# A two-layer graph network in one program: dense steps moved between stages, look-ups three ahead, smaller first output groups

### Which function is being tuned?

```python
edge_index = jnp.stack([src, dst])
# L0: embedding, then two layers:  h = relu(bn(segment_sum(T[etype, src] * norm, dst) + h @ self_loop))
x = _layernorm(x + _L0_gnn_ref(x, ..., src, dst, edge_type_8))
# L1: h = sum over types of mean over edges (x[src]) @ W_r  + x @ root + bias1
#     then attention over each node's edges and itself (4 heads):
#     out = segment_sum(xl[s2] * softmax_by_node(leaky_relu(a_src[s2] + a_dst[d2])), d2) + gat_bias
x = _layernorm(x + _L1_gnn_ref(x, edge_index, edge_type_8, ...))
return x
```

### Which lines change?

Four things. (1) In layer 1, every sixth step instead of every third takes a second dense step. By the ranges in `schedule()` that takes 33 dense steps instead of 37 out of the layer's 28 steps, and leaves 35 instead of 31 for the items of the scores. (2) In the scores, from item 5 on, the odd sub-blocks' centering product goes to BK3 instead of BK7. (3) The look-ups run 3 groups ahead of the gathers of layer 1, not 6. (4) The final stage begins with groups of 1, 1 and 2 tiles (27 groups instead of 25). One sum in the attention gets a lower bound of 1e-30, as one instruction in the place of one.

```diff
--- before.py
+++ after.py
@@ -32,7 +32,8 @@
     LN_EPS, BN_EPS, SLOPE = 1e-5, 1e-3, 0.2
 
 
-    GRP = [[(t, min(4, T - t)) for t in range(0, T, 4)]] * 4
+    GRP = [[(t, min(4, T - t)) for t in range(0, T, 4)]] * 3
+    GRP.append([(0, 1), (1, 1), (2, 2)] + [(t, min(4, T - t)) for t in range(4, T, 4)])
     NG = [len(g) for g in GRP]
     FIRST = [sum(NG[:l]) for l in range(5)]
     J = (B, B, R)
@@ -199,7 +200,7 @@
         BK = [ctx.enter_context(nc.psum_tensor(f"BK{k}", [P, 512], f32)) for k in range(8)]
 
 
-        EARLY = 6
+        EARLY = 3
 
 
 
@@ -268,7 +269,7 @@
                 items.append(("scores", 3, g, rest[k[0]:k[1]]))
             return items
 
-        DENSE = {0: lambda s: 2 + int(s % 3 == 0), "relations": 0, "between": (0, 4, 2), 1: lambda s: 1 + int(s % 3 == 0), 2: lambda s: 0}
+        DENSE = {0: lambda s: 2 + int(s % 3 == 0), "relations": 0, "between": (0, 4, 2), 1: lambda s: 1 + int(s % 6 == 0), 2: lambda s: 0}
         ITEMS = schedule()
 
         def first_products(s):
@@ -282,8 +283,11 @@
             return 0 if l < 2 else min(max(s - 1, 0), NG[2]) if l == 2 else NG[2]
 
 
-        TURNS = {k - 2 for kind, l, i, steps in ITEMS for k in steps if l == 0 or (kind, l) == ("between", 1)}
-        OTHER_BANK = [q for q in sorted(TURNS) if q >= 0 and q % 2]
+
+        FIRST_TURNS = {k - 2 for kind, l, i, steps in ITEMS for k in steps if l == 0 or (kind, l) == ("between", 1)}
+        TURNS = FIRST_TURNS | {k - 2 for kind, l, i, steps in ITEMS for k in steps if kind == "scores" and i >= 5}
+        OTHER_BANK = [q for q in sorted(TURNS) if 0 <= q <= NSUB and q % 2]
+        FIRST_USES = [q for q in OTHER_BANK if q in FIRST_TURNS]
 
         def norm_bank(q):
             return BK[3] if q in OTHER_BANK else BK[7]
@@ -765,7 +769,7 @@
                 pe.wait_ge(srcT_ready, min(n + 2, NG[0]) if l == 0 else n + 1)
                 pe.wait_ge(rows_taken, n)
                 if l == 1 and g == 0:
-                    pe.wait_ge(z_ready, OTHER_BANK[-1] + 1)
+                    pe.wait_ge(z_ready, FIRST_USES[-1] + 1)
                 bank = BK[3] if l else BK[0]
                 if l != 2:
                     nc.tensor.matmul(bank[:, 0:c], ones3[:, :], bc_mid(b, w), start=True, stop=False)
@@ -1486,7 +1490,7 @@
                 o = FM[:, h * P:(h + 1) * P]
                 last = nc.vector.scalar_tensor_tensor(out=o, in0=ff[:, :], scalar=CO[:, h:h + 1], in1=o, op0=ALU.mult, op1=ALU.add)
             link(last)
-            link(nc.vector.tensor_tensor(FM, FM, SF, ALU.add))
+            link(nc.vector.scalar_tensor_tensor(out=FM, in0=FM, scalar=1.0e-30, in1=SF, op0=ALU.max, op1=ALU.add))
             link(nc.vector.reciprocal(FM, FM))
```

### What does the profiler show before the change?

How to read it: one execution, slowest core, us unless ns; L and a number is a source line. 1 busy time by engine, 2 the same in 40 slices (tenths; PEclk the granted TensorE clock), 3 DMA queues, 4 the chain that set the end, 5 groups by cost and what they waited for, 6 DMA issues and landing times. The chain is left out here.

```text
span 1414.6 us, 20348 instructions
## 1 busy us (share of the span) xinstructions
PE 1172.4 (83%) x5820; PEld 781.9 (55%) x5820; DVE 985.1 (70%) x2628; ACT 723.2 (51%) x1978; POOL 877.4 (62%) x811
## 2 busy tenths in 40 slices
PE   0499879999999599899999699999999688349770
PEld 0266646767667456556666455555556565238550
DVE  5877546666666469799998577666674787679760
ACT  0246656667768547677787722222223487314330
POOL 6778777777777787777730277750001777407775
PEclk9889989999999889999999899999999799559995
DMA  6387788878786446677774322221221232103321
GB/s 158 79 260 222 178 140 203 251 226 256 205 200 186 127 139 188 180 218 220 217 224 151 115 52 63 67 58 51 51 58 53 74 107 90 57 22 94 101 65 34
DMA packets 192228, 192.46 MB, mean 136 GB/s; under 512 B 30489, under 2 KB 153279, under 8 KB 191878
## 3 DMA queue, kind: packets, MB, share of 16 engines
q1 hardware_dynamic: 163406, 168.20, 41.5%
q0 software_dynamic: 25184, 21.18, 6.3%
q10 hardware_dynamic: 3528, 1.77, 0.6%
HBM read 142.58 MB, written 66.19 MB: 148 GB/s over the span
## 5 line engine op out<-in xcount | busy, mean ns | idle before, releaser
L557 POOL DMA_INDIRECT G<-l_d,slot_i x98 | 102.5, 1045 | 176.4 <-issue 176.4
L759 PE MATMUL BK<-CBM,V 128*128 128x512 f32 (+1 forms) x400 | 181.0, 596 | 0.5 <-DVE CBM L1276 0.5
L557 POOL DMA_INDIRECT G<-y_d,slot_i x98 | 114.2, 1165 | 105.8 <-issue 105.8
L751 PE MATMUL BK<-CBM,V 128*128 128x512 f32 (+1 forms) x400 | 172.3, 584 | 0.0
L1276 DVE TENSOR_TENSOR CBM<-CBM,EW 128x2048 f32<-128x2048 f32 (+1 forms) x50 | 112.4, 2248 | 69.8 <-ACT EW L962 69.6
L677 PEld LDWEIGHTS BK<-KC,pT 128*128 128x128 f32 x782 | 108.6, 201 | 75.2 <-issue 65.1
L618 POOL DMA_INDIRECT out<-CBM,lead_i x98 | 98.3, 1003 | 82.3 <-ACT CBM L1065 52.8
L1319 DVE TENSOR_TENSOR_SCAN EW<-FLG,EW,BK 128x512 f32<-128x512 uint8 x96 | 120.5, 1255 | 40.1 <-PE BK L751 25.5
L677 PE MATMUL BK<-KC,pT 128*128 128x129 f32 x782 | 117.2, 288 | 31.7 <-DVE Z L1253 31.4
L1295 DVE SCALAR_TENSOR_TENSOR CBM<-TYP,EW 128x512 f32<-128x512 uint8 (+1 forms) x200 | 122.9, 677 | 27.8 <-PE BK L751 26.9
L588 POOL DMA_INDIRECT slot_i<-sm_d,src_i x98 | 115.4, 1178 | 31.5 <-issue 29.6
(11 more groups left out here) (316 smaller groups left out, 2560.4 us busy)
## 6 DMA issues: line engine op xcount, KB each, us to landing
CBM<-cb_d SPq DMA_DIRECT2D x48, 1024.0 KB, 7.0
XB<-in_x SPq DMA_DIRECT2D x130, 192.0 KB
out<-Z SPq DMA_DIRECT2D x130, 192.0 KB, 2.0
xs_d<-G SPq DMA_DIRECT2D x24, 256.0 KB, 7.4
hT_d<-EW SPq DMA_DIRECT2D x24, 256.0 KB
h_d<-EW SPq DMA_DIRECT2D x24, 256.0 KB
EW<-hT_d SPq DMA_DIRECT2D x24, 256.0 KB, 4.1
EW<-xs_d SPq DMA_DIRECT2D x24, 256.0 KB, 7.2
```

The costliest lines, as they stand in the source:

```text
L557: g_.indirect_dma_start(out=to[:, t, :], out_offset=None, in_=table, in_offset=bass.IndirectOffsetOnAxis(ap=idx[:, t:t + 1], axis=0), boun ...
L751: last = nc.tensor.matmul(u, V[2][:, r * D:(r + 1) * D], TYPED[q % 3][:, r % B * 512:r % B * 512 + c], start=False, stop=(r == R - 1))
L759: last = nc.tensor.matmul(u, V[l][:, b * D:(b + 1) * D], cb[:, b, :], start=False, stop=(b == B - 1))
```

### How fast was the old version?

| | before |
|---|---|
| time, median of 3 runs | 1419.25 us (1418.69 to 1424.22) |
| the profiled execution's own time | 1416.34 us |
| its span | 1414.6 us |
| PE busy | 1172.4 us (83%) |
| DVE busy | 985.1 us (70%) |
| POOL busy | 877.4 us (62%), 811 instructions |
| ACT busy | 723.2 us (51%) |
| mean granted TensorE clock | 0.927 |

### Faster or slower?

The kernel now needs 1.4% less time.

The changed kernel takes 1400.44 us (median of 4 runs, 1398.35 to 1402.3) against 1418.97 us (1418.62 to 1424.22) for the kernel before in the same comparison; the ratio is 0.986, with a 95% interval of 0.9831 to 0.989. The profiled execution took 1402.04 us, its span is 1400.3 us, the mean granted TensorE clock 0.933 (0.927 before).

The account below looks back on a forecast made before the run. GpSimd's gathers and a close TensorE were taken to bound layer 1, gathers the scores, scatters the end. Gains of 17 us in layer 1, minus 2, plus 2, make 17 us: 1402 us, range 1393 to 1411 us.

Parts of the forecast that it names:

- 17 us gained in layer 1: Layer 1, the second layer: earlier gathers and four dense steps fewer bring the last transpose from 762.7 to near 745 us.
- 2 us lost in the scores: Scores: 98 gathers set 134 us; 35 dense steps instead of 31 need about 130 us; 2 us counted lost.
- 2 us gained at the end: Final stage: first scatter some 4 us earlier, about half given back in gaps between small groups; 2 us gained.
- that turn at group 22: Layer 1: TensorE follows GpSimd up to group 22, about 725 us, then needs two steps of 10 us.
- 16 us from TensorE: Layer 1: four dense steps fewer take 16 us from TensorE, not adding fully to the 14 us of earlier gathers.
- The term that was mis-sized: Start of layer 1's gathers: near 460 us instead of 474.4 us, 14 us earlier, with look-ups three ahead.
- The store of the node rows: Before layer 1's gathers: the table's last store, issued at 456.2 us, lets gathers start near 460 us.
- the second bank: Scores: with two banks the wait for the one bank, 19.8 us, is mostly gone, so 35 dense steps need less than 130 us.
- a first scatter 4 us earlier: Final stage: with one tile in the first group, the first scatter, at 1276.0 us, comes some 4 us earlier.
- The strongest way to a slower kernel: Scores' dense steps not sped up, 16 us come back; layer 1 gains only 7 us: 1428 us; slower at all 0.03.
- The 0.78 of the prediction: Scores: the lower clock at which dense steps would go in the case that ends at 1428 us.

### Why was the prediction right?

Forecast were 1402 us, and 1400.4 us were measured. The prediction added three terms to the 1419 us of before: 17 us gained in layer 1 (the second layer), 2 us lost in the scores, 2 us gained at the end.

**What stopped layer 1.** The prediction said that TensorE and GpSimd run close to each other in the second layer: TensorE 11.2 us a step, GpSimd 11.5 us for four gathers and four look-ups, TensorE starved at the start and behind at the end. The traces bear this out. In the changed kernel TensorE waits for gathers up to the twentieth of 25 groups (at 695.85 us), and then works off what lies ready in 9.5 to 14.7 us a step; the prediction had put that turn at group 22.

**The main cause.** Most of the gain comes from the first gather of the second layer no longer standing behind 24 look-ups but behind 12. Measured from the first look-up, the first gather comes after 15.7 us instead of 31.3 us, and the stage's last transposes come 12.4 us earlier. With the look-ups put back to six groups ahead and nothing else, the kernel took 1415.4 us instead of 1400.4 us; with the look-ups three ahead and 37 dense steps in the layer, as before, it took 1405.5 us; with both put back it took 1420.2 us. (Of the kernel before, measured beside each, that is 0.997, 0.990 and 1.000, and 0.986 for the whole change.) GpSimd's sum of work isn't smaller: its last gather starts at 728.8 us instead of 723.4 us. But at the end TensorE is behind its gathers: with six ahead and 37 dense steps no transposes wait for a gather in the 193 us up to the last ones (from 571.86 us on), so nearly all of an earlier start comes out at the end. With 37 dense steps, the transposes of the eleventh group come 15.3 us earlier after the first look-up (144.6 us instead of 159.9 us), those of the last group 12.4 us. Of the head start of 15.6 us, 12 look-ups of 1.3 us, four fifths survive to the end of the layer.

**The dense steps.** The prediction took 16 us from TensorE (four steps of 4 us) and said that most of it wouldn't be seen, since GpSimd sets the pace meanwhile. So it is, as far as one trace for each kernel tells: the four steps fewer are worth 4.7 us on the clock (1420.2 us with both parts undone, 1415.4 us with the four steps moved and the look-ups still six ahead) and 3.9 to 4.1 us in the traces. Another 8 us come back as waiting for gathers: the transposes wait 37.5 us with 33 dense steps and look-ups six ahead, 29.4 us with 37. Where the remaining 4 of the 16 us are isn't shown.

**The sum for the layer.** 17 us were forecast and 12.4 us are in the two profiles. The term that was mis-sized is the start: the prediction let the look-ups begin at 443.1 us and the first gather near 460 us, but in the changed kernel's profile they begin at 448.7 us, of which 3.3 us are a longer wait for the last store into the table of slots (5.2 us instead of 1.9 us). Nothing in the change touches that part, and the kernel with look-ups and dense steps as before had a wait of 6.1 us: the one profile of before was the favourable one, whether by chance isn't shown (the five others have 5.2 to 6.1 us). The store of the node rows, which the prediction took as the limit near 460 us, didn't hold the gathers up: it was issued at 452.3 us, and the first gather follows the twelfth look-up after the usual 0.3 us. From the first look-up on, the layer takes 301.5 us: 18.1 us less than before (319.6 us) and 16.5 us less than with both parts undone (318.0 us). That is the 17 us of the forecast. In the same way the whole time fell by 18.5 us between the medians and by 14.3 us between the two profiles.

**The scores.** Forecast was a loss of 2 us for 35 dense steps in place of 31; there is none (134.7 us before, 134.2 us after, from the first gather to the attention). The gathers set this stage. A dense step takes 3.5 us there, not 3.7 us, and the four fill time that DVE spent waiting for gathers: 23.9 us with two banks and 31 steps, 6.7 us with two banks and 35 (17.9 us in the kernel before, with one bank). The prediction expected the second bank to help with that. It isn't needed: with one bank the kernel took 1402.6 us, which can't be told from 1400.4 us. The waits for the bank were real (19.8 us in sum), but they were TensorE's, and the step hardly depends on them: it takes 3.48 us with one bank and 3.45 us with two. With two banks TensorE waits for the squares of ScalarE instead, and DVE does a step with a score product without any wait in both cases; TensorE, ScalarE and DVE are each busy for 90 to 95% of that stretch, so which of them sets the 3.45 us isn't shown. This point of the prediction was wrong, and it cost nothing, since the four steps had room anyway.

**The small first groups.** Forecast was a first scatter 4 us earlier and a net gain of 2 us. The first scatter comes 8 us earlier, measured from the start of the attention (50.1 us to 41.9 us), and the net gain is 1.8 us: from there to the end 188.7 us before, 186.9 us after, and 186.9 to 187.5 us in the four other kernels with small groups. About 6 of the 8 us are given back: the first scatters wait for their rows (1.3, 2.3 and 1.7 us between the groups) and four of them take 1.2 to 1.5 us instead of 1.0 us; then the rest go one after the other as before. So the forecast had half of the gain at the start and gave too little of it back; that the net came out at 2 us is luck. A difference of that size can't be seen in the times: with only this and the two banks left of the change the kernel took 1420.2 us, against 1420.6 us. The lower bound in the sum of the attention has no cost of its own in these spans; it wasn't tried alone.

**The other side.** The strongest way to a slower kernel was that the moved steps don't fit in the scores, so that 16 us come back and the kernel takes 1428 us. No kernel here shows that, with two banks or with one. Nor were the steps held at a low clock: the granted clock of the scores was 0.82 before and 0.88 after, and 1.00 where the steps follow each other in 3.45 us. The 0.78 of the prediction is a mean from 1090 to 1250 us, into the attention.

### To carry to other kernels

Work that has to be done ahead of a stage delays it by all that is put in front: if the same queue serves both, run ahead by no more than the latency needs. Three groups were enough here, since no gather waited for its look-up; one or two groups weren't tried. The queue's sum of work stays the same, and the gain is still nearly the whole delay, as long as the consumer is the one that is behind at the end. Work taken from an engine that waits for another counts only for the steps in which it doesn't wait, here about a quarter of it. A wait of one engine that is removed gives next to nothing where the engines of the chain are all nearly full: here 0.03 us of a step of 3.48 us.

### What wasn't expected of the hardware

The wait between the last store into a table and the first look-up in it was 1.9 us in one profile and 5.2 to 6.1 us in the five others, with the same instructions. Single records of an indirect DMA on GpSimd take 2 to 3 us instead of 1.0 us (up to 3.1 us in the look-ups, 3.7 us in the gathers of the first layer), at other places in each profile. Together they move the start of the look-ups by up to 8 us, half of the effect looked for, so that stages had to be compared from a common mark. A gather's record on GpSimd says nothing of its landing: the fourth gather of the first group starts at 468.35 us, its record ends 1.0 us later, and the transposes that need the group start at 471.42 us, after a wait for it. By the Trainium skill, Perfetto Trace Analysis, "Summary: the profiler window per engine type", the record of a DMA issued from GpSimd ends when the descriptors are written, and the data movement is hidden; the trace agrees, with 1.0 us for the record and 3.1 us from the fourth gather's start to the first transposes.
